# Attention block: q and k as two float32r parts in 64-row tiles, masked maxima in one pass, PSUM banks by table

**Profiler page.** The page is one execution under the profiler, slowest core; times in us unless marked ns, Lnnn a source line. Parts: engine busy times, 40 slices in busy tenths (PEclk is TensorE's granted clock), DMA queues, the critical chain, the costliest instruction groups (busy, mean ns, idle before and its releaser), DMA issues.

```text
span 130.8 us, 2115 instructions; the slowest of 8 cores (125.7 to 130.8 us)
## 1 busy us (share of the span) xinstructions
PE 110.0 (84%) x616; PEld 59.4 (45%) x616; DVE 93.0 (71%) x279; ACT 74.2 (57%) x162; POOL 55.0 (42%) x124
## 2 busy tenths in 40 slices
PE   1907969249999988996999999999999999998760
PEld 0205748135787634433355543644325644425440
DVE  5057879908198897896999987969779656025892
ACT  4501266500246816975846978797958799982100
POOL 6024655300134965484606743556036608141311
PEclk9999999975799999999999999999999999999998
DMA  2892019999906977240000000000000040002002
GB/s 46 225 276 94 12 42 134 119 123 110 100 0 108 110 84 127 70 92 7 0 4 0 0 8 4 0 0 0 4 5 0 0 167 3 0 5 80 0 0 80
DMA packets 11651, 7.31 MB, mean 56 GB/s; under 512 B 1416, under 2 KB 11336, under 8 KB 11640
## 3 DMA queue, kind: packets, MB, share of 16 engines
q1 hardware_dynamic: 11272, 6.69, 32.6%
q10 hardware_dynamic: 272, 0.39, 1.2%
q0 software_dynamic: 96, 0.10, 0.7%
HBM read 2.10 MB, written 1.05 MB: 24 GB/s over the span
## 4 chain that ended last, share of the span: by engine, by line
PE 62%; DMA 15%; DVE 7%; SPq 7%; ACT 3%; issue 3%; POOL 1%; POOLq 0%; DVEq 0%
PE ps_o L507 13%; PE ps_work L485 12%; PE ps_work L459 11%; PE ps_e L423 6%; DMA QS<-q_split 5%; DMA QS<-mT_sb 5%; DMA x_sb<-x 5%; SPq L337 5%; PE ps_e L539 4%; PE ps_e L556 3%; PE ps_work L465 3%; PE ps_o L405 2%; PE ps_e L520 2%; DVE ln_stats L819 1%; SPq L329 1%
## 5 line engine op out<-in xcount | busy, mean ns | idle before, releaser
L643 ACT ACTIVATE PT<-ps_work 128x512 f32<-128x512 f32 x80 | 42.7, 614 | 5.5 <-PE ps_work L485 5.2
L780 DVE CUSTOM_DVE_ANT_0 masked_scores<-ps_work,causal 128x384 bf16<-128x384 f32 (+1 forms) x64 | 36.3, 620 | 5.8 <-PE ps_work L459 4.9
L459 PE MATMUL ps_work<-KS,QS 96*128 96x128 bf16 (+3 forms) x128 | 27.1, 313 | 4.6 <-DMA QS<-q_split 4.5
L977 POOL TENSOR_SCALAR_AFFINE_SELECT PT<-PT 128x512 f32<-128x512 f32 x32 | 19.4, 634 | 14.3 <-ACT PT L643 14.2
L485 PE MATMUL ps_work<-QS,KS 99*128 99x512 bf16 x80 | 23.3, 381 | 2.0 <-DMA QS<-mT_sb 1.9
L925 POOL TENSOR_TENSOR ln_rstd<-ln_veps,powexp 128x1 f32<-128x1 f32 (+1 forms) x20 | 11.6, 579 | 27.2 <-DVE ln_veps L823 15.6
L507 PE MATMUL ps_o<-PT,V 128*32 128x512 f32 x160 | 20.9, 603 | 0.0
L774 DVE TENSOR_REDUCE m_raw<-ps_work 128x2 f32<-128x512 f32 (+1 forms) x24 | 15.4, 684 | 7.7 <-PE ps_work L465 7.7
L459 PEld LDWEIGHTS ps_work<-KS,QS 96*128 96x128 bf16 x128 | 11.9, 104 | 15.8 <-issue 5.9
L485 PEld LDWEIGHTS ps_work<-QS,KS 99*128 99x128 bf16 x80 | 6.9, 97 | 15.0 <-DVE m_raw L780 3.8
L423 PE MATMUL ps_e<-xT,wqkv_sb 128*128 128x256 f32 x32 | 10.3, 480 | 0.0
(11 more groups left out here) (85 smaller groups left out, 144.6 us busy)
## 6 DMA issues: line engine op xcount, KB each, us to landing
QS<-q_split SPq DMA_DIRECT2D x24, 128.0 KB, 4.6
x_sb<-x SPq DMA_DIRECT2D x4, 256.0 KB, 7.6
block_out<-outb SPq DMA_DIRECT2D x8, 128.0 KB, 1.8
KS<-k_split SPq DMA_DIRECT2D x21, 32.0 KB, 4.3
wout_sb<-wout SPq DMA_DIRECT2D x1, 512.0 KB, 7.9
wqkv_sb<-wqkv ACTq DMA_DIRECT2D x1, 384.0 KB, 6.7
dish_sb<-dish SPq DMA_DIRECT2D x1, 128.0 KB, 8.4
QS<-mT_sb SPq DMA_DIRECT2D x8, 12.0 KB
```

Of the source, the lines that this page charges most:

```text
L459: last = nc.tensor.matmul(bank[:, w * i:w * (i + 1)], QS[0:KR, b, h0 + i, P * qt:P * (qt + 1)], KS[0:KR, b, (h0 + i) // HG, 0:w], start=(i ...
L643: nc.scalar.activation(PT[:, s % RING, :], work_bank("s", s)[:], ACT.Exp).then_inc(exp_done, 1)
L780: nc.vector.tensor_tensor_reduce(out=masked_scores[:, n % 3, 0:w], in0=bank[:, 0:w], in1=causal[:, S - w:S], scale=1.0, scalar=NEG, op0=AL ...
L977: nc.gpsimd.affine_select(out=v, in_=v, compare_op=ALU.is_ge, fill=0.0, base=0, pattern=[[0, HG], [1, P]], channel_multiplier=-1).then_inc ...
```

**Starting point.**

| | before |
|---|---|
| time, median of 3 runs (range) | 132.07 us (131.49 to 132.51) |
| the profiled execution: span of the slowest core | 130.8 us (cores 125.7 to 130.8) |
| PE busy | 110.0 us (84%) x616 |
| PE weight loads | 59.4 us (45%) |
| DVE busy | 93.0 us (71%) x279 |
| ACT busy | 74.2 us (57%) x162 |
| POOL busy | 55.0 us (42%) x124 |
| chain that ended last | PE 62%, DMA 15%, DVE 7%, SP queue 7%, ACT 3% |
| DMA, q stacks | 24 issues of 128 KB, 4.6 us from issue to landing |

**Task.**

```python
# x: (16, 512, 256) float32; 16 heads of 16, 4 kv heads; here per core (2, 512, 256)
def attn(x):                                     # 16 query heads share 4 key heads
    q, k, v = x @ Wq.T, x @ Wk.T, x @ Wv.T       # (b, h, s, 16)
    scores = einsum('bhqd,bhkd->bhqk', q, repeat(k)) * 16 ** -0.5 + causal
    return (softmax(scores) @ repeat(v)).merge_heads() @ Wo.T
def ffn(x):
    return x @ weight.T + x.reshape(b, s, 4, 64).sum(-2) @ disha
x = x + layernorm(attn(layernorm(x)))
x = x + layernorm(ffn(layernorm(x)))
```

**Change tried.** q and k are split into two float32r parts; three products of parts (high high, high low, low high) and one row of the maximum per part stand in 64 rows, interleaved, so that heads 0 to 7 stand in rows 0 to 63 and heads 8 to 15 in rows 64 to 127. Consecutive maxima and consecutive scores alternate between the two halves. QS is set to zero and KS to minus one first, by ScalarE and GpSimd. The matmul that added the causal mask is gone: every head's maximum is now one VectorE instruction that adds the mask and reduces. All eight PSUM banks are given out by one table. The units run in another order. The layernorm 3 variance moves from VectorE to ScalarE, as do layernorm 2 and 4 of most units; units 2 to 7 end with one VectorE instruction where units 0 to 5 before had one on ScalarE and one on GpSimd. Half of the first layernorm's last step moves to GpSimd, the sum of the ffn weights to VectorE. The input loads are one unit each.

```diff
-    Q_PART = [HI, HI, MID, HI, MID, LO]
-    K_PART = [HI, MID, HI, LO, MID, HI]
-    KR = len(Q_PART) * DH
-    KM = KR + 3
-    RING = 16
+    TILE = 64
+    Q_PART = [HIGH, HIGH, LOW]
+    K_PART = [HIGH, LOW, HIGH]
+    RING = 24
-    UNIT_AT = [(b, 2 * half + t) for b, half in PART_AT for t in range(2)]
+UNIT_ORDER = [(0, 0), (0, 1), (0, 2), (0, 3), (1, 3), (1, 2), (1, 1), (1, 0)]
+    GROUPS = [0, 2, 1, 3]
-        QS = sb("QS", [P, B, H, S], BF16)
-        KS = sb("KS", [P, B, KVH, S], BF16)
+        QS = sb("QS", [P, B, TH, S], F32R)
+        KS = sb("KS", [P, B, TG, S], F32R)
-        ps_work = [ps(f"ps_work{i}") for i in range(5)]
-        ps_o = ps("ps_o")
-        ps_e = [ps("ps_e0"), ps("ps_e1")]
+        ps_bank = [ps(f"ps_bank{i}") for i in range(8)]
+        def bank(step, n):
+            return ps_bank[BANK_OF[step, n]]
...
+        def stack_q(queue, j, n):
+            b, t0 = PART_AT[j][0], PW * PART_AT[j][1]
+            queue.dma_start(QS[n:P:ROWS, b, :, t0:t0 + PW].bitcast(F32),
+                            q_split[:, j % SLOTS, Q_PART[n]].bitcast(F32)).then_inc(q_stacked[j], 16)
...
             def max_tile(n):
                 for i in range(k):
-                    last = nc.tensor.matmul(bank[:, w * i:w * (i + 1)], QS[0:KR, b, h0 + i, P * qt:P * (qt + 1)],
-                                            KS[0:KR, b, (h0 + i) // HG, 0:w], start=(i == 0), stop=(k == 1),
+                    s = h0 % TH + i
+                    last = nc.tensor.matmul(bank("max", n)[:, w * i:w * (i + 1)],
+                                            QS[row:row + TILE, b, s, P * qt:P * (qt + 1)],
+                                            KS[row:row + TILE, b, s % TG, 0:w], start=True, stop=True,
                                             skip_group_check=True)
-                if k > 1:
-                    diagonal = bank[:, 0:w * k].rearrange("p (h k) -> p h k", h=k)[:, :, w - P:w]
-                    last = nc.tensor.matmul(diagonal, identb[:],
-                                            causal[:, S - P:S].unsqueeze(1).broadcast_to([P, k, P]), start=False,
-                                            stop=True, skip_group_check=True)
...
             def score_tile(s):
-                                 KS[0:KM, b, g, P * kt:P * (kt + 1)],
-                                 QS[0:KM, b, HG * g:HG * (g + 1), P * qt:P * (qt + 1)],
+                row, i = TILE * (g // TG), g % TG
+                                 KS[row:row + TILE, b, i, P * kt:P * (kt + 1)],
+                                 QS[row:row + TILE, b, i:TH:TG, P * qt:P * (qt + 1)],
...
             def max_reduce(n):
-                if k > 1:
-                    nc.vector.tensor_reduce(m_raw[:, u % 2, h0:h0 + k],
-                                            bank[:, 0:w * k].rearrange("p (h k) -> p h k", h=k), AX.X,
-                                            ALU.max).then_inc(max_reduced, 1)
-                else:
-                    dve.wait_ge(max_reduced, n - 2)
-                    nc.vector.tensor_tensor_reduce(out=masked_scores[:, n % 3, 0:w], in0=bank[:, 0:w],
+                for i in range(k):
+                    done = MAX_DONE[n] - k + i
+                    if done >= 3:
+                        dve.wait_ge(max_reduced, done - 2)
+                    nc.vector.tensor_tensor_reduce(out=masked_scores[:, done % 3, 0:w], in0=bank("max", n)[:, w * i:w * (i + 1)],
                                                    in1=causal[:, S - w:S], scale=1.0, scalar=NEG, op0=ALU.add,
-                                                   op1=ALU.max, accum_out=m_raw[:, u % 2, h0:h0 + 1]
+                                                   op1=ALU.max, accum_out=m_raw[:, u % 2, h0 + i:h0 + i + 1]
                                                    ).then_inc(max_reduced, 1)
...
-            def ln3_var(u):
-                nc.vector.bn_stats(ln3.stats[:, u, :], tsum[:, u % KEEP, :]).then_inc(ln3.stats_done, 1)
-                nc.vector.bn_aggr(ln3.mv[:, u, :], ln3.stats[:, u, :]).then_inc(ln3.var_done, 1)
-                nc.vector.tensor_scalar(slack4[:, u:u + 1], ln3.mv[:, u, 1:2], EPS, EPS, ALU.add,
-                                        ALU.mult).then_inc(slack4_ready, 1)
+                for u in at(ACT_AT, "ln3_squares", place):
+                    act.wait_ge(tsum_ready, u + 1)
+                    sum_squares(ln3, tsum[:, u, :], neg_mean[:, ROWS_OF[u]:ROWS_OF[u] + 1], u)
...
-    "ln2_var": dict(enumerate([87, 87.02, 87.03, 87.03], 4)),
-    "ln4_var": dict(enumerate([87.02, 87.02, 87.04, 87.04], 4)),
-    "finish_last": dict(enumerate([87.04, 87.04], 6)),
+    "ln2_var": dict(enumerate([8703], 7)),
+    "ln4_var": dict(enumerate([8706], 7)),
+    "finish_last": dict(enumerate([8703, 8704, 8705, 8705, 8706, 8706], 2)),
-        "ffn": dict(enumerate([23.04, 29.03, 37, 55, 68, 77, 79, 79], 0)),
+    "ffn": dict(enumerate([1700, 2800, 7900, 7904, 7905, 7906, 7907, 7907], 0)),
+    "out_project": dict(enumerate([900, 1800, 3400, 6700, 7900, 7903, 7904, 7904], 0)),
```

More of the change, by code:

```diff
@@ new lines @@
+    "finish_out": dict(enumerate([1102, 2300], 0)),
+}
+SP_AT = {
+    "stack_high_k": dict(enumerate([1, 2, 5, 8], 0)),
+    "stack_low_k": dict(enumerate([1, 3, 4, 8], 0)),
+    "stack_high_q": dict(enumerate([0, 2, 5, 7], 0)),
+    "stack_low_q": dict(enumerate([0, 1, 6, 8], 0)),
+    "stack_m": dict(enumerate([3, 3, 5, 8, 8, 8, 9, 9], 0)),
+    "store_out": dict(enumerate([8, 8, 9, 9, 9, 9, 9, 9], 0)),
+}
+BANKS = (
+    "0012321014567204567201416372416320461502450612451062415062406125730624517230461572364105271637052360"
+    "7142307601432765013427605374621503462501362305142651304625103764251067342036571206537126053217653042"
+    "17656420317642103764257651476576715465767"
+)
@@ L91, in sandwich_kernel @@
+KEEP_AT = {'transpose_x': {0: 12}}
+UNIT_ORDER = [(0, 0), (0, 1), (0, 2), (0, 3), (1, 3), (1, 2), (1, 1), (1, 0)]
 def sandwich_kernel(nc, x, wqkv, wout, dish2, out):
-    F32, BF16 = mybir.dt.float32, mybir.dt.bfloat16
+    F32, F32R, BF16 = mybir.dt.float32, mybir.dt.float32r, mybir.dt.bfloat16
     ALU = mybir.AluOpType
@@ L104, in sandwich_kernel @@
     PARTS = UNITS // 2
+    SLOTS = 2
     HALVES = NT // 2
@@ L132, in sandwich_kernel @@
-    HEADS_OF = [4, 2, 1, 1]
-    MAX_TILES = [(u, h) for u in range(UNITS) for h in range(0, H, HEADS_OF[UNIT_AT[u][1]])]
-    MAX_FIRST = [MAX_TILES.index((u, 0)) for u in range(UNITS)] + [len(MAX_TILES)]
+    TILE = 64
+    HIGH, LOW = 0, 1
+    Q_PART = [HIGH, HIGH, LOW]
+    K_PART = [HIGH, LOW, HIGH]
+    ROWS = TILE // DH
+    MAX_ROW, MAX_STEP = len(Q_PART), TILE // 2
+    TH = H // 2
+    TG = KVH // 2
+    RING = 24
+    ZERO_STEPS = 4
+    ZERO_HEADS = TH // ZERO_STEPS
+    KEEP = 4
+    LOAD_AT = [(b, t) for b in range(B) for t in range(NT)]
@@ new lines, in sandwich_kernel @@
+    PART_AT = [(b, half) for b in range(B) for half in range(HALVES)]
+    UNIT_AT = UNIT_ORDER
+    ROWS_OF = [LOAD_AT.index(unit) for unit in UNIT_AT]
+    PART_OF = [rows // 2 for rows in ROWS_OF]
+    GROUPS = [0, 2, 1, 3]
+    TILES = [(u, g, kt) for u in range(UNITS) for kt in range(UNIT_AT[u][1], -1, -1) for g in GROUPS]
+    FIRST = [TILES.index((u, GROUPS[0], UNIT_AT[u][1])) for u in range(UNITS)] + [len(TILES)]
+    HEADS_OF = [4, 2, 1, 1]
+    MAX_TILES = [(u, TH * m + s) for u in range(UNITS) for s in range(0, TH, HEADS_OF[UNIT_AT[u][1]])
+                 for m in range(2)]
@@ L135, in sandwich_kernel @@
+    MAX_DONE = [sum(HEADS_OF[UNIT_AT[u][1]] for u, _ in MAX_TILES[:n + 1]) for n in range(len(MAX_TILES))]
+    NEED = [[2 * b + half for half in range(qt // 2 + 1)] for b, qt in UNIT_AT]
+    NEW_PARTS = [[j for j in NEED[u] if not any(j in NEED[v] for v in range(u))] for u in range(UNITS)]
     MASKED = [s for s, (u, g, kt) in enumerate(TILES) if kt == UNIT_AT[u][1]]
+    LN1_AT = [(0, 1), (1, 1), (2, 2), (4, 2), (6, 2)]
+    POOL_FROM = sum(k for i, (a, k) in enumerate(LN1_AT) if i in DVE_AT["ln1_apply"])
@@ L137, in at, with places @@
+    PE_STEPS = ["max_tile", "turn_m", "pv", "transpose_x", "project_kv", "project_q", "turn_v", "wf_means", "turn_o",
+                "turn_o_normed", "out_project", "turn_x2", "ffn"]
     def at(table, step, place):
         return [i for i, p in table.get(step, {}).items() if p == place]
-    def places(table):
-        return sorted({p for step in table.values() for p in step.values()} | set(range(-1, len(MAX_TILES))))
+    def places(table, main):
+        return sorted({p for step in table.values() for p in step.values()} | {100 * i for i in range(main)})
@@ L244, in sandwich_kernel @@
[L244 to L253, removed]
+        ps_bank = [ps(f"ps_bank{i}") for i in range(8)]
+        WORK = []
+        for place in places(PE_AT, len(TILES)):
+            WORK += [("s", place // 100)] if place % 100 == 0 and place >= 0 else []
+            for step in PE_STEPS:
+                if step == "pv":
```

(158 more changed lines are left out.)

686 lines of the change are left out of this document (307 added, 379 removed), and 9 rows, old and new, of the table PE_AT.

**Outcome.** Change in run time: -16.8%.

The kernel after takes 109.7 us (median; 109.41 to 109.95), the one before 131.94 us (131.49 to 132.51) on the same chip: a ratio of 0.832, 95% interval 0.828 to 0.836. Some executions of a kernel show a lower granted clock on part of the cores and take longer; comparisons rest on the others.

The account below looks back on a forecast made before the run. VectorE was to become the limit: 95 us busy, with idle time of 7 us at the start, 5 in the middle and 14 at the end, gives 121 us, 11 less than 132; 8 times in 10 between 114 and 129.

Parts of the forecast that it names:

- TensorE sets the pace of the kernel before: Between the first maxima and the last PV sum TensorE is the limit: busy 24.91 of 25 us, VectorE 20.87.
- 20 us would come off it: TensorE's work in scores, maxima and mask matmuls: about 17 us from overlapping halves and 3.5 us of mask matmuls go.
- VectorE becomes the limit, at 95 us busy and 26 idle: After the change VectorE stays near 95 us busy and limits the kernel; with its idle time 121 us.
- the rise of 16 us for maxima in one pass: VectorE's row maxima: 73 us in all with masked one-pass instructions, where they cost 57 before.
- The 14 us to be taken off VectorE: Layernorm 3, most of layernorm 2 and 4 and half of the first leave VectorE, some 14 us.
- 26 us of idle time on VectorE, 7 at the start, 5 in the middle, 14 at the end: VectorE's waits over the whole span, added to its 95 us of work to give 121 us.
- Overlap of the two halves takes 17 of 34 us off TensorE: Scores and maxima, 17 us each: if float32r streams at bf16 pace and 64-row halves overlap, about 17 us go.
- The mask matmuls are 3.5 us of TensorE: Matmuls adding the causal mask to the maxima cost TensorE about 3.5 us, which go with them.
- The first maximum comes 6 us earlier: At the start, three q stacks replace six and there is one split less: first maximum about 6 us earlier.
- The end gives back 3 us: Behind the last score stands the ffn of six units, 6 x 0.86 us on TensorE, giving back some 3 us.
- The way to the other side, float32r at a quarter of the pace: Scores and maxima at float32's pace: 34 us become 136, halved 68, kernel about 150 us; slower by over 1% had 0.12.

**Why the prediction was wrong: a full VectorE was taken for the limit and priced too high.**

The direction was right. The time, 109.7 us, lies below the predicted 121 and below its range of 114 to 129.

- **TensorE sets the pace of the kernel before.** It fits: there it is busy 71.9 of the 74 us from the first exp to the last, and with 3.2 us less of TensorE's work and 2.7 more of VectorE's it got 1.8 us faster. That 20 us would come off it was too much: its busy time fell by 12.4 us, from 110.0 to 97.6.
- **VectorE becomes the limit, at 95 us busy and 26 idle: the step that failed.** VectorE was busy 80.9 us, 14 less than forecast, and it was not the limit: with 11 us less work on it alone, the kernel after gained 0.6 us, within the noise. The term that was mis-sized is the rise of 16 us for maxima in one pass, 73 us in place of 57. The 73 was added up from durations with accumulator reads, and the 57 is close to busy times, in which overlap counts once. By durations and reads on both sides it is 73 and 61, 12 us more; by pace it is 32 x (0.21 + 0.345 + 0.475 + 0.61) = 52 us and about 50. Measured, in the kernel before with one-pass maxima alone, VectorE rose by 2.7 us. The 14 us to be taken off VectorE were right: 93.0 + 2.7 - 14 = 82.
- **26 us of idle time on VectorE, 7 at the start, 5 in the middle, 14 at the end.** The sum came out, 107.7 - 80.9 = 26.8 us, by luck: it was 8.6 us up to the first maximum, 10.0 up to the last exp and 8.2 behind it.
- **Overlap of the two halves takes 17 of 34 us off TensorE.** Oversized: with neighbouring maxima and scores in the same half of the rows the kernel was 4.0 us slower and TensorE busy 4.6 us longer.
- **The mask matmuls are 3.5 us of TensorE.** Right in the kernel before, where their removal took 3.2 us of busy time and 1.8 us of the time. Missed for the new form: put back among maxima of 64 rows they cost the kernel after 12.8 us. Four maxima and a mask then took 0.91 us, and by themselves 0.31 and 0.22.
- **The first maximum comes 6 us earlier.** It came 8.6 us earlier, and the first exp 14. With x loaded in pairs of units again the kernel after took 112.4 us, 2.7 more. The clock was no term of the sum: from 28 to 42 us it was 0.77 in the kernel before, and from 19.4 us on it was 1.00 in the one after. That 24 stack transfers in place of 48 matter further on was missed: with each cut in two the kernel took 119.2 us, 9.5 more. The first exp came 2.4 us later and the last one 8.1: the loss is mostly in SyncE's row of issues of 0.62 us behind the first exp, and in the wait and the lower clock that followed.
- **The end gives back 3 us.** Near enough: from the last exp on it is 2.5 us longer.
- **The way to the other side, float32r at a quarter of the pace.** It did not come: 80 scores of 512 columns are 22.4 us of TensorE's busy time where they were 23.3. Their weight load takes 184 ns in place of 97, mostly hidden.

**The main cause of the measured outcome** is that TensorE, which sets the pace from the first maximum to the last exp in both kernels, has less to do and waits less: 12.4 us less busy time and 10.7 us less idle time in a profiled execution that is 23.1 us shorter. Four parts of the change carry this. With all four undone the kernel after took 135.5 us, 25.8 more and slower than the kernel before. Undone one by one they cost:

- 12.8 us for the mask matmuls, which VectorE's one-pass maxima replace. They cost that only among maxima of 64 rows; dropped from the kernel before, with its 96 rows, they gave 1.8 us. Most of the 12.8 is a loss that 64 rows would have brought and the change avoids, no gain over before.
- 9.5 us for the stacks in 48 transfers in place of 24, which leave TensorE waiting.
- 4.0 us for the overlap of the two halves.
- 2.7 us for loads of single units.

What the order of units, the bank table and float32r carry each alone was not tried.

On the 64-row matmuls: the Trainium skill, page "TensorE: Matmul & The Clock Gate", section "The mechanism", says from traces that a weight load runs under matmuls in flight only where the row groups differ. In the kernel before with only four of the six products, and so 64 rows in bfloat16, a change between 64 and 128 rows cost 0.10 us, about the 0.095 us of a weight load, which agrees that this load isn't hidden. That kernel was slower by 4.9 us or more, and with the rows of the maxima alone cut from 96 to 64 the kernel before took 140.7 us, 9.0 more. But with neighbours in the same half, 18 matmuls took 1.61 us, 0.089 each, with weight loads of 184 ns: there the loads were hidden too, so here the measurement decides against the rule taken alone. The Trainium skill's section "Step-by-step: what each phase is for", on the same page, has a background weight buffer as a second way, which fits that row; that a change of height shuts this way is argued, not shown.

On the stacks: the Trainium skill's page "DMA: Bandwidth & Descriptors", section "Issuing engines are not separate DMA queues", calls the sequencer's time to initiate a DMA usually small relative to the DMA. By the traces it was 0.62 us a transfer beside 2.2 to 2.9 us to landing, and it decided in the kernel with 48 stack transfers, since SyncE's queue carried them all.

**What to carry to other kernels.**

Price instructions of one engine by the distance of their starts, not by mean durations, which overlap, and ask of a second full engine what the time does when it alone is relieved. Count the transfers that one queue must issue ahead of a wait: at 0.62 us each they can cost more than their bytes. In this kernel a full-height matmul between 64-row ones cost several times itself, while heights of 96, 99 and 128 followed one another freely: before making matmuls shorter, look at what stands between them.

**What the runs showed of the hardware that had not been expected.**

- Making 128 matmuls shorter in rows, 64 for 96, with all else the same, made the kernel 6.8% slower and TensorE's busy time about 8 us longer. At a height of 96 four maxima and the mask matmul behind them took 0.22 us each at full clock; at 64 rows, in the kernel before with four of the six products, 0.32 us each.
- A full-height mask matmul behind four maxima of 64 rows in float32r made the group 0.91 us long where its parts by themselves are 0.31 and 0.22.
- A masked maximum of VectorE that lasts 0.285 us and is followed by an accumulator read of 0.081 repeats every 0.21 us.
- Waits at the start come back as clock. In the kernel before TensorE was busy 2.48 of the 7 us from 22 to 29, and its granted clock from 28 to 42 us was 0.77, between its levels of 1.2 GHz (0.5) and 2.4 GHz (1.0). In the kernel with four parts undone TensorE was busy 1.42 of the 4 us from 20 to 24, and its clock was 0.50 from 24 to 30 us, the lower level throughout, though it was busy all that time.
